# A transformer layer on eight cores: weight-scale chunks moved between the key blocks of attention, a lag of two in the attention matmuls, and loads issued in pieces

## The edit

Three parts. (1) The scale chunks use three buffers (the third is rbc), each chunk is loaded by two DMAs of half the columns, and one chunk is emitted behind each key block's exponential, in place of 24 behind each head; the fold's small row moves from rbc to lrec. (2) The row-sum and value matmuls of a key block are emitted two blocks after its score matmul. (3) The loads of w1 and w2 are issued in four pieces each, taking turns, and those of w3, of the stored hidden values (hs) and of the quantized ones (q3s) in two.

```diff
+    scale_slots = [wfl[:, 0:1024], wfl[:, 1024:2048], rbc[:, 0:1024]]
+    scale_sems = [sW0, sW1, sW2]
...
-            sl = i % 2
-            sW = sW0 if sl == 0 else sW1
-            wfree = scale_state["se"][i - 2] if i >= 2 else 0
-            st("sync", lambda e, i=i, sl=sl: e.dma_start(
-                out=wfl[:, sl * 1024:(sl + 1) * 1024], in_=scale_chunks[i]),
-               waits=[(sSE, wfree)], inc=sW, inck=16)
+            sl = i % 3
+            sW = scale_sems[sl]
+            slot = scale_slots[sl]
+            wfree = scale_state["se"][i - 3] if i >= 3 else 0
...
+            for cc in range(2):
+                st("sync", lambda e, i=i, slot=slot, cc=cc: e.dma_start(
+                    out=slot[:, cc * 512:(cc + 1) * 512],
+                    in_=scale_chunks[i][:, cc * 512:(cc + 1) * 512]),
+                   waits=(first_w if cc == 0 else []), inc=sW, inck=16)
...
+            def emit_lav(kkc, qh=qh, ps_y=ps_y, ps_l=ps_l):
+                wexp = w_exp[(h, qh, kkc)]
+                st("tensor", lambda e, kkc=kkc, ps_l=ps_l: e.matmul(
+                    ps_l[:, 0:512], onesb[:, :], esb[:, kkc * 512:(kkc + 1) * 512],
+                    start=(kkc == 0), stop=(kkc == NKC - 1)),
...
+                st("tensor", lambda e, kkc=kkc, qh=qh, ps_y=ps_y, vslot=vslot,
+                   h=h: e.matmul(
+                       ps_y[:, 0:512],
...
                     waits=([(sMM, w_smm), (sMM, prev_avdone), (sDBG2, sDBG2.n)]
                            if kkc == 0 else [(sMM, w_smm)]))
...
+                if kkc >= 2:
+                    emit_lav(kkc - 2)
+                emit_scale(1)
+            emit_lav(NKC - 2)
+            emit_lav(NKC - 1)
...
-        emit_scale(24)
...
+        for cc in range(4):
+            st("sync", lambda e, dc2=dc2, cc=cc, w_dst1=w_dst1: e.dma_start(
+                out=w_dst1[:, cc * 512:(cc + 1) * 512],
+                in_=w1_d[dc2][:, 4 * cc:4 * cc + 4, :]),
+               waits=([(sVE, w_tern.get(dc2 - 2, 0))] if cc == 0 else []),
+               inc=sW, inck=16)
+            st("sync", lambda e, dc2=dc2, cc=cc, w_dst2=w_dst2: e.dma_start(
+                out=w_dst2[:, cc * 512:(cc + 1) * 512],
+                in_=w2_d[dc2][:, 4 * cc:4 * cc + 4, :]),
+               inc=sW, inck=16)
...
-            st("sync", lambda e, dgq=dgq, k3=k3, wslc=wslc: e.dma_start(
-                out=wslc[:, 0:512], in_=w3_d[dgq, k3]),
-               waits=[(sVE, w_f3.get(("tern", k3 - 2), 0))], inc=sW, inck=16)
+            for cc in range(2):
+                st("sync", lambda e, dgq=dgq, k3=k3, wslc=wslc, cc=cc: e.dma_start(
+                    out=wslc[:, cc * 256:(cc + 1) * 256],
+                    in_=w3_d[dgq, k3][:, cc * 256:(cc + 1) * 256]),
+                   waits=([(sVE, w_f3.get(("tern", k3 - 2), 0))] if cc == 0 else []),
+                   inc=sW, inck=16)
```

More of the change, by code:

```diff
@@ L203, in build @@
     sW1 = K.sem("sW1")
+    sW2 = K.sem("sW2")
+    sW3 = K.sem("sW3")
     sLB = K.sem("sLB")
@@ L496, in emit_fold @@
         w1 = sB[2].n
-        st("sync", lambda e, j=j: e.dma_start(out=rbc[0:1, 0:128],
+        st("sync", lambda e, j=j: e.dma_start(out=lrec[0:1, 0:128],
                                               in_=bnc_d[8 + j:9 + j, 0:128]),
@@ L500, in emit_fold @@
         w2 = sB[3].n
-        w3 = st("vector", lambda e: e.reduce_sum(out=rbc[0:1, 128:129],
-                                                 in_=rbc[0:1, 0:128], axis=AX.X),
+        w3 = st("vector", lambda e: e.reduce_sum(out=lrec[0:1, 128:129],
+                                                 in_=lrec[0:1, 0:128], axis=AX.X),
                 waits=[(sB[3], w2)])
         st("sync", lambda e, j=j: e.dma_start(out=bnc_d[8 + j:9 + j, 128:129],
-                                              in_=rbc[0:1, 128:129]),
+                                              in_=lrec[0:1, 128:129]),
            waits=[(sVE, w3)], inc=sB[2], inck=16)
@@ L518, in emit_fold @@
             out=wsc[:, j:j + 1], in0=wsc[:, 3 + j:4 + j], scalar1=0.5)))
+    scale_slots = [wfl[:, 0:1024], wfl[:, 1024:2048], rbc[:, 0:1024]]
+    scale_sems = [sW0, sW1, sW2]
+    w_ln1_dve_done = sVE.n
+    w_ln1_se_done = w_h
     def emit_scale(nmax):
@@ L525, in emit_scale @@
             scale_state["i"] = i + 1
-            sl = i % 2
-            sW = sW0 if sl == 0 else sW1
-            wfree = scale_state["se"][i - 2] if i >= 2 else 0
-            st("sync", lambda e, i=i, sl=sl: e.dma_start(
-                out=wfl[:, sl * 1024:(sl + 1) * 1024], in_=scale_chunks[i]),
-               waits=[(sSE, wfree)], inc=sW, inck=16)
+            sl = i % 3
+            sW = scale_sems[sl]
+            slot = scale_slots[sl]
+            wfree = scale_state["se"][i - 3] if i >= 3 else 0
+            first_w = ([(sSE, wfree)] if i >= 3 else
+                       ([(sVE, w_ln1_dve_done), (sSE, w_ln1_se_done)]
+                        if sl >= 2 else []))
+            for cc in range(2):
[3 more added lines that the diff above has]
+                   waits=(first_w if cc == 0 else []), inc=sW, inck=16)
             wld = sW.n
@@ L534, in emit_scale @@
             scale_state["se"][i] = st(
-                "scalar", lambda e, sl=sl, col=col: e.activation(
-                    out=wfl[:, sl * 1024:(sl + 1) * 1024],
-                    in_=wfl[:, sl * 1024:(sl + 1) * 1024],
+                "scalar", lambda e, slot=slot, col=col: e.activation(
+                    out=slot, in_=slot,
                     func=AF.Abs, accum_out=accw[:, col:col + 1]),
@@ L710, in build @@
             ps_l = psG if qh == 0 else psH
+            def emit_lav(kkc, qh=qh, ps_y=ps_y, ps_l=ps_l):
[3 more added lines that the diff above has]
+                    start=(kkc == 0), stop=(kkc == NKC - 1)),
+                   waits=[(sSE, wexp)] + ([(sVE, w_lrowcp)] if kkc == 0 else []),
+                   inc=(sMM if kkc == NKC - 1 else None))
+                st("tensor", lambda e, kkc=kkc, qh=qh, ps_y=ps_y, vslot=vslot,
+                   h=h: e.matmul(
+                       ps_y[:, 0:512],
+                       vslot[:, kkc * 256 + (h % 2) * 128: kkc * 256 + (h % 2) * 128 + 128],
+                       esb[:, kkc * 512:(kkc + 1) * 512],
+                       start=(kkc == 0), stop=(kkc == NKC - 1)),
+                   inc=(sMM if kkc == NKC - 1 else None))
             for kkc in range(NKC):
@@ L755, in build @@
                waits=[(sSE, w_exp[(e_head, 1, NKC - 1)])], inc=sDBG2, inck=16)
-        emit_scale(24)
     st("sync", lambda e: e.dma_start(out=lrec[:, :], in_=bnc_d[32:48, 0:1024]),
-       waits=[(sLB, sLB.n)], inc=sLR, inck=16)
+       waits=[(sLB, sLB.n),
+              (sVE, scale_state["fold"][-1] if scale_state["fold"] else 0)],
+       inc=sLR, inck=16)
     w_lrl = sLR.n
@@ L1071, in build @@
         sW = sW0 if dc2 % 2 == 0 else sW1
[L1072 to L1078, removed]
+        w_dst1 = wfl if dc2 % 2 == 0 else wfl2
+        w_dst2 = wfl2 if dc2 % 2 == 0 else wfl
+        for cc in range(4):
[8 more added lines that the diff above has]
+               inc=sW, inck=16)
         w_wld = sW.n
@@ L1223, in build @@
                 hsl2 = hch[:, (k3 % 2) * 1024:((k3 % 2) + 1) * 1024]
[L1224 to L1230, removed]
+                for cc in range(2):
+                    st("sync", lambda e, k3=k3, hsl2=hsl2, cc=cc: e.dma_start(
+                        out=hsl2[:, cc * 512:(cc + 1) * 512],
+                        in_=hs_d[k3, :, cc * 512:(cc + 1) * 512]),
+                       waits=([(sVE, w_f3.get(("lad", k3 - 2), 0)),
+                               (sHS[0], sHS[0].n), (sHS[1], sHS[1].n),
+                               (sHS[2], sHS[2].n), (sHS[3], sHS[3].n)]
+                              if k3 < 2 else
+                              [(sVE, w_f3.get(("lad", k3 - 2), 0))])
+                       if cc == 0 else [],
+                       inc=sHRp, inck=16)
                 w_hr = sHRp.n
@@ L1267, in build @@
             else:
[L1268 to L1273, removed]
+                for cc in range(2):
+                    st("sync", lambda e, k3=k3, qsl=qsl, cc=cc: e.dma_start(
+                        out=qsl[:, cc * 512:(cc + 1) * 512],
+                        in_=q3s_d[k3, :, cc * 512:(cc + 1) * 512]),
+                       waits=(([(sQS[0], sQS[0].n), (sQS[1], sQS[1].n)] if
+                               (dgq == 1 and k3 < 2) else []) +
+                              [(sMM, w_f3.get(("mm", k3 - 2), 0))])
+                       if cc == 0 else [],
+                       inc=sHRp, inck=16)
                 w_qrdy = ("d", sHRp.n, sHRp)
```

## The computation

```python
def _L0_attn_ref(x, wq, wk, wv, wo):            # 16 heads of 128, T = D = 2048
    q, k, v = (proj(wq), proj(wk), proj(wv))
    q, k = apply_rope(q, k, sin, cos)
    att = softmax(einsum('bhqd,bhkd->bhqk', q, k) / sqrt(HD))
    y = einsum('bhqk,bhkd->bhqd', att, v)
    return y.transpose(0, 2, 1, 3).reshape(b, t, c) @ wo.T

def weight_quant(w):
    scale = 1.0 / clip(mean(abs(w)), EPS, None)
    return clip(round(w * scale), -1, 1) / scale

def _L0_ffn_ref(x, w1, w2, w3):                 # w1, w2: 8192 x 2048, w3: 2048 x 8192
    h = silu(bitlinear(x, w1)) * bitlinear(x, w2)   # activations in 8 bits, weights by weight_quant
    return bitlinear(h, w3)

h = layernorm(x) * (1 + ca) + sa
x = x + ga * _L0_attn_ref(h, wq, wk, wv, wo)
h = layernorm(x) * (1 + cb) + sb
x = x + gb * _L0_ffn_ref(h, w1, w2, w3)
```

## Where the time went without the edit

| | |
|---|---|
| time, median of 3 | 10238.13 us (10228.5 to 10241.62) |
| profiled execution, its time and span | 10234.02 us, 10232.4 us |
| busy: TensorE, VectorE, ScalarE | 3574.1 (35%), 3765.1 (37%), 1250.0 us (12%) |
| chain that ended last, by engine | VectorE 34%, TensorE 24%, DMA 22%, ScalarE 9% |
| the same, largest line | loads of w into wfl, 17% |
| reading of a chunk's accumulator on ScalarE | 384 times 186 ns |
| loads of w: 512 KB, 1024 KB, 256 KB, median time to landing | 4.2, 6.8, 2.9 us |

### Its profile

The page is one execution under the profiler, slowest core; times in us unless marked ns, Lnnn a source line. Parts: engine busy times, 40 slices in busy tenths (PEclk is TensorE's granted clock), DMA queues, the critical chain, the costliest instruction groups (busy, mean ns, idle before and its releaser), DMA issues.

```text
span 10232.4 us, 50531 instructions; the slowest of 8 cores (10148.5 to 10232.4 us)
## 1 busy us (share of the span) xinstructions
PE 3574.1 (35%) x12512; PEld 1300.1 (13%) x12512; DVE 3765.1 (37%) x5792; ACT 1250.0 (12%) x1963; POOL 51.7 (1%) x100
## 2 busy tenths in 40 slices
PE   2344454445445334004444444444011110112555
PEld 1111111112112011001111111111000000001111
DVE  3231111111011012783322222232777777774333
ACT  0223232232232302000000000000000000000000
POOL 0000000000000000000000000000000000000000
PEclk8666666566566566556666766666555555556878
DMA  9503232232232232001111111111000000002434
GB/s 152 93 13 104 61 85 80 58 101 68 62 99 60 91 87 80 21 0 46 65 56 65 56 65 56 56 64 56 22 25 25 25 25 25 22 25 85 133 126 128
DMA packets 206685, 655.78 MB, mean 64 GB/s; under 512 B 24067, under 2 KB 40454, under 8 KB 185856
## 3 DMA queue, kind: packets, MB, share of 16 engines
q1 hardware_dynamic: 192576, 560.27, 16.8%
q0 software_dynamic: 13824, 92.28, 5.4%
HBM read 693.97 MB, written 50.51 MB: 73 GB/s over the span
## 4 chain that ended last, share of the span: by engine, by line
DVE 34%; PE 24%; DMA 22%; ACT 9%; issue 8%; DVEq 1%; SPq 1%; ACTq 0%; POOLq 0%
DMA wfl<-w 17%; DVE sm L1252 7%; PE ps L1099 6%; DVE tmpb L1249 4%; PE ps L1110 4%; ACT esb L725 3%; PE ps L731 3%; PE ps L1310 3%; PE ps L714 2%; PE ps L737 2%; ACT wfl L535 2%; DMA mring<-wmod 2%; DVE sm L1047 2%; DVE ternB L1094 1%; DVE ternA L1088 1%
## 5 line engine op out<-in xcount | busy, mean ns | idle before, releaser
L1310 PE MATMUL ps<-q3c,ternA 128*128 128x512 bf16 x2048 | 683.1, 498 | 2345.9 <-DVE ternA L1288 2344.9
L1099 PE MATMUL ps<-q,ternA 128*128 128x512 bf16 x2048 | 593.4, 461 | 1460.9 <-DVE ternB L1094 1460.9
L1252 DVE TENSOR_TENSOR sm<-sm,tmpb 128x512 f32<-128x512 f32 x1024 | 708.8, 692 | 109.9 <-DVE tmpb L1249 4.1
L1310 PEld LDWEIGHTS ps<-q3c,ternA 128*128 128x128 bf16 x2048 | 227.0, 118 | 2801.6 <-issue 2708.9
L628 PE MATMUL ps<-h_sb,wsl 128*128 128x512 bf16 x1024 | 273.2, 427 | 745.2 <-ACT kraw L640 745.2
L535 ACT ACTIVATE wfl<-wfl 128x1024 f32<-128x1024 f32 x384 | 405.6, 1056 | 733.5 <-DMA wfl<-w 704.8
L1123 DVE TENSOR_TENSOR rbc<-ps,du1b 128x512 f32<-128x512 f32 x128 | 88.5, 692 | 1082.3 <-PE ps L1110 1075.4
L747 DVE COPY rows<-ps 1x512 f32<-1x512 f32 x32 | 21.7, 679 | 1253.5 <-PE ps L737 1213.4
L1249 DVE TENSOR_SCALAR tmpb<-sm 128x512 f32<-128x512 f32 x1024 | 437.5, 427 | 111.0 <-DVE sm L1252 2.7
L731 PE MATMUL ps<-esb,onesb 128*128 128x512 bf16 x512 | 298.2, 582 | 515.0 <-ACT esb L725 515.0
L725 ACT ACTIVATE esb<-ps,consts 128x512 bf16<-128x512 f32 x512 | 351.8, 687 | 917.2 <-PE ps L714 915.5
(11 more groups left out here) (199 smaller groups left out, 4150.6 us busy)
## 6 DMA issues: line engine op xcount, KB each, us to landing
wfl<-w SPq DMA_DIRECT2D x384, 512.0 KB, 4.2
wfl<-w SPq DMA_DIRECT2D x128, 1024.0 KB, 6.8
wfl<-w SPq DMA_DIRECT2D x256, 256.0 KB, 2.9
mring<-wmod POOLq DMA_DIRECT2D x24, 2048.0 KB, 19.0
q3c<-q3s SPq DMA_DIRECT2D x192, 256.0 KB, 2.7
xst<-x2s SPq DMA_DIRECT2D x32, 512.0 KB, 3.8
hs<-hch SPq DMA_DIRECT2D x128, 128.0 KB, 1.7
hch<-hs SPq DMA_DIRECT2D x64, 256.0 KB, 2.9
```

The lines of the kernel that those rows point to most:

```text
L1099: st("tensor", lambda e, th=th, kc=kc: e.matmul((psA if th == 0 else psB)[:, 0:512], ternA[:, kc * 128:(kc + 1) * 128], q12[:, kc * OWN + ...
L1252: st("vector", lambda e, tb=tb, bb=bb: e.tensor_tensor(out=tb, in0=tb, in1=bb, op=ALU.subtract))
L1310: tsl=tsl: e.matmul(psx[:, 0:512], tsl[:, di * 128:(di + 1) * 128], qsl[:, th * 512:(th + 1) * 512], start=(k3 == 0), stop=(k3 == NFC - 1)),
```

## Timing with the edit

Run time went down by 9.0%.

The changed kernel takes 9316.72 us, the kernel before 10231.7 us on the same chips (medians of 8 runs each): a ratio of 0.9104, 95% interval 0.9093 to 0.9116, 915 us less. The forecast was 9370 us.

A forecast was written before the change was run, and what follows sets the result against it. The prediction saw three stages running one wait after another, with ScalarE then needing at least 2.0 us in 384 attention blocks. Passes -770, blocks -228, split loads and folds +132 gave -866 us: 9370 us, range 9220 to 9550.

The forecast's parts named there:

- the exposed passes: Attention: weight-chunk passes on ScalarE behind each head, about 770 us exposed, are removed as stretches of their own.
- the folds: Folds of the scale, now inside attention: add 30 us.
- The lag behind the chunks: Attention blocks: 384 with a chunk at 2.2 us, 128 without at about 1.3 us; 1011 us, 228 us less.
- the floor that the prediction had named: Attention blocks with a chunk: ScalarE's exponential, chunk, accumulator read and gaps take at least 2.0 us.
- The buffers: Attention chunk loads: three buffers must bring 512 KB in at least 2.0 us, where two took 2.9; 2.2 us taken.
- The split loads: Feed-forward stages: same bytes in more, smaller pieces; 51 us more in 64 chunks, 51 us more in the last stage.
- The last stage's term: Last feed-forward stage: split loads add 0.2 us in each of 256 steps, 51 us.
- The cause that the prediction named: Feed-forward loads: their queue spends 0.38 to 0.44 us per issue; six more issues may cost 0.8 us a chunk.
- The rival: Attention: chunk stream holds exponentials to 4.6 us a block (+700 us), split loads cost 190 us: 10360 us; slower 0.02.

The follow-up runs named there:

- the lag alone: Kernel before with sum and value matmuls two blocks late, the 24 chunks still behind each head, loads whole: 9401.1 against 10199.93 us (one run).
- the chunks alone: Changed kernel with sum and value matmuls back behind their own exponential, chunks between blocks, loads split: 9650.72 against 10196.4 us (one run).

## Afterwards

### Why the prediction was right

The kernel became 9% faster because attention lost two chains of waits. One was the passes over w1, w2 and w3: 24 chunks in a row on ScalarE behind each head, with the next head's projections waiting for ScalarE. The other was the order of matmuls, in which TensorE waited for the exponential of every key block; now the row-sum and value matmuls come two blocks late, when their exponential is done. From the first score matmul to the output projection attention went from 3014 to 1901 us, 1113 us: the exposed passes gave 774 us, the blocks 308 us, and the matmuls of the key projections, which ran faster, 30 us. The feed-forward loads, issued in pieces, gave 164 us back.

**The exposed passes.** The prediction took the wait of the key projections for ScalarE (745 us), less 45 us of ordinary evictions, plus the last pass before the output projection (71 us): 770 us. In the trace that wait fell from 745 to 52 us, and the stretch before the output projection from 181 to 100 us: 774 us. Size and mechanism were right. With the chunks moved between the blocks and the matmuls left in their old order, attention became 787 us shorter (742 us on the slowest core). The chunk, 1.25 us with its accumulator read, then lay in time in which ScalarE had waited for scores: the block went from 2.42 to 2.43 us. The 30 us that the prediction added for the folds, which reduce the sums over the partitions inside attention, do not show in the total: three waits of 15 us before value projections took the place of one of 48 us, and these projections waited 122 us in all where they had waited 126.

**The lag behind the chunks.** With the row-sum and value matmuls two blocks late and the chunks between the blocks, the prediction took 2.2 us for a block with a chunk and 1.3 us for one without, 228 us less than before. The blocks became 308 us shorter, and the kernels with and without the lag differ by 306 us in attention (2208 us without it, 1902 with it; 371 us on the slowest cores): this term was too small by a quarter. Blocks with a chunk take 2.11 us in the mean: 2.02 us, the floor that the prediction had named, when the chunk is there in time, and 0.09 us for late loads, where 0.2 had been put on top. Blocks without one were taken at TensorE's pace at the 1.2 GHz level. They start a head so, at 1.28 us, and then run at 0.78 us, the 2.4 GHz level, paced by the exponential: 0.82 us in the mean.

**The two gains do not add up.** In the attention stretch the lag alone gained 800 us and the chunks alone 787 us; both together gained 1093 us (medians of cores). With the lag alone a block takes 0.82 us in the mean; the chunk brings 384 of them back to 2.11 us, 384 x 1.29 = 495 us out of the passes' 774. So moving the chunks, once the lag is in, is worth 279 us by this sum, 292 us by the measured stretches. The prediction's sum held because it costed the block with both in it, and not each part against the kernel before.

**The buffers.** The prediction asked that three buffers bring 512 KB in about 2 us where two had taken 2.9. They did: ScalarE waited 41 us for 384 chunks. With two buffers it waited 252 us, and a block with a chunk took 2.6 us in place of 2.11, which is worth some 180 us.

**The split loads.** Predicted +51 us in the first feed-forward stage and +51 us in the last; the traces show +82 and +95 us, and undoing the split took 164 us off. The direction was right, the size too small by a third to a half. The last stage's term was spread over all 256 steps; the first pass lost 1 us in 64 steps, the other three 94 us in 192 steps, where one step's issues on the sync queue grew from 0.80 to 1.75 us. The cause that the prediction named, the queue's time per issue, is borne out in the last stage: with pieces over strided or neighbouring partitions a step's issues took 2.4 us and the loss was 187 and 194 us. That is agreement of sizes over four kernels; a run that lengthened the issues alone was not made. In the first feed-forward stage it is not settled. There the last byte of a chunk came 1.7 us later after the first issue than with whole loads, for 3.3 us more of issuing; pieces with whole rows over strided partitions took longer to issue than columns, 4.9 against 4.2 us, and the stage was no longer (2581.6 against 2586.5 us), so the shorter rows of the columns may have their part.

The Trainium skill ("DMA: Bandwidth & Descriptors", Rules for kernel authors) advises to coalesce many small transfers into one large one and says of two transfers to disjoint partition halves "Don't bother". The trace agrees: hs, q3s and w3, each loaded in two halves of 64 partitions, brought the last stage from 2934.5 to 3128.2 us. The same page (Issuing engines are not separate DMA queues) calls the time to initiate a DMA "usually small relative to the DMA itself". Here that held for one piece and not for a row of them: a piece of w3 took 0.43 us to issue and 2.4 us to land, but eight issues of w1 and w2 took 4.1 us, and the ternary that waits for them began 9.97 us after the first.

**The sum.** Predicted -968 us in attention (the passes and blocks, less the folds' 30 us) and +102 us behind it; measured -1113 and +176 us on the profiled cores. Both terms were too small, by 145 and 74 us, in opposite directions, and the total came out at 9317 us where 9370 was forecast. That it came so close is in part luck. The rival, a chunk stream that holds the exponentials back to 4.6 us a block, did not come: the block took 2.11 us with three buffers, and 2.6 us even with two.

### What to carry to other kernels

Work of a filler kind (here the sums of magnitudes) belongs between the steps of a loop that runs one wait after another, where its engine waits anyhow; but cost the loop with filler and pipelining both in it, because the engine that carries the filler can become the bound, as ScalarE did here at 2.02 us a block. A load that is waited for at once gained nothing here from being cut into pieces issued by the same queue: in each of the three cuts the last byte came later, by 0.6 to 1.1 us in the last stage and by 1.3 to 4.6 us in the first feed-forward stage.

### What the runs showed of the hardware beyond what was expected

- TensorE's clock differed with the order of work: in the half heads with a chunk in each block its matmuls started 0.38 to 0.43 us apart beside waits of 0.58 us, at a mean granted clock of 0.50 to 0.61 of full speed (0.50 is the 1.2 GHz level); without chunks, starts went to 0.21 us and the clock to 1.00 (the 2.4 GHz level) by the second half of each head. With the lag alone the mean granted clock of the whole stretch was 0.76 against 0.62 before.
- The sync queue's time per issue depends on the cut: 0.32 to 0.45 us for whole loads, for 32 neighbouring partitions and for most pieces over columns (0.6 to 0.7 us for the last two of eight), 0.59 us for 32 strided partitions and for 64 partitions, strided or not.
- Pieces of 32 neighbouring partitions land late: the last byte of a chunk came 12.4 us after the first issue, with strided ones of the same size 9.1 us, and the first feed-forward stage took 2790.2 us with them, 2581.6 us with strided ones.
